# Eight expert-weight slots, and six groups' rows summed through DRAM rows

### What is the reference?

```python
# attention
x = x + ga * _L0_attn_ref(h, wq, wk, wv, wo)
h = _layernorm(x, axis=-1) * (1 + cb) + sb
# experts: T = 1024 tokens, E, K, H, I = 64, 6, 256, 176, CAP = 32
scores = softmax(x @ gate_w.T, axis=-1)
topk_w, topk_i = top_k(scores, K)
...
buf = zeros((E, CAP + 1, H)).at[flat_i, slot].set(x[token_ids])
g = einsum('ech,ehi->eci', buf, w_gate)
u = einsum('ech,ehi->eci', buf, w_up)
y = einsum('eci,eih->ech', silu(g) * u, w_down)
out_slots = y[flat_i, slot] * (flat_w * valid)[:, None]
y = out_slots.reshape(T, K, H).sum(axis=1)
shared = silu(h @ sw_gate) * (h @ sw_up) @ sw_down
x = x + gb * (y + shared)
```

### What does the change do?

- The ring has eight slots. The seventh and eighth lie in memory that attention, the shared expert and its weights used; the seventh is loaded after the sixth, the eighth once the tail of the last batch is done.
- For the first six groups `place` is not built. A 128x128 matrix (`same_s`) that says which slots of the group hold the same token sums them: two matmuls. VectorE copies the sums out, and GpSimd adds them to rows of a DRAM tensor of zeros (`rest_d`) by an indirect DMA with an add, one after the other. Slots whose token stands earlier in the group go to rows beyond the tokens.
- `same_s` is made from the tokens of the slots, stored to DRAM and read back to all partitions.
- In step 12 ScalarE waits for the six and issues the read of the 1024 rows; VectorE adds the parts of batches 1 and 3 to the accumulators, GpSimd those of batches 0 and 2 to `x_s`.
- The additions of a group come one step earlier than before, the order of the last ones differs, and the loops over groups are written out.

```diff
-RING = 6
+RING = 8
 ROW_BUFS = 6
 ROW = D + EXPERTS
-PEELED = GROUPS % RING
-ROUNDS = GROUPS // RING
+
+SPREAD = 6
+REST_STEP = 12
+REST_ROWS = T + 2 * P
...
+            if u < 6:
+                mem, at = ((slots, 0), (slots, SLOT), (rotation, 0), (slots, 2 * SLOT), (slots, 3 * SLOT), (slot_a, 0))[u]
+                base = mem[:, at:at + SLOT]
+                gu, wa, wb = base[:, 0:2 * n], base[0:IA, 2 * n:2 * n + PER * D], base[:, 2 * n + PER * D:SLOT]
+            elif u == 6:
+                gu, wa = slots[:, 4 * SLOT:4 * SLOT + 2 * n], swap_b[0:IA].rearrange("p r h s -> p (r h s)")
+                wb = slot_a[:, SLOT:SLOT + HALF * D]
+            else:
+                gu, wa = last_gu[:], last_wa[0:IA, :]
+                wb = swg_s[:].rearrange("p c n -> p (c n)")[:, 0:HALF * D]
+
+            return (gu.rearrange("p (m j c i) -> p m j c i", m=2, j=PER, c=DC),
+                    wa.rearrange("p (j d) -> p j d", j=PER), wb.rearrange("p (j d) -> p j d", j=HALF))
...
+        out_tmp = slots[:, TT * D:2 * TT * D].rearrange("p (b t d) -> p b t d", b=BATCH, t=BT)
+        rest = slots[:, 0:TT * D].rearrange("p (t d) -> p t d", t=TT)
...
+        summed = [*(swu_s[:].rearrange("p c n -> p (c n)")[:, i * D:(i + 1) * D] for i in range(2)),
+                  *(h_t[:, i] for i in range(2)), *(area[:, 5268 + i * D:5268 + (i + 1) * D] for i in range(3))]
...
+            sp.wait_ge(zero_ready, 1)
+            sp.dma_start(rest_d.rearrange("(t p) d -> p t d", p=P),
+                         zero_s[:].bitcast(F32).unsqueeze(1).to_broadcast([P, REST_ROWS // P, D])).then_inc(rest_zero, 16)
...
+            sp.wait_ge(*roped(BATCH - 1, 9))
+            load_slot(6, 6)
             for b in range(BATCH):
                 sp.dma_start(gb_all[:, b, :], mod_d[b, 3 * D:4 * D].partition_broadcast(P)).then_inc(in_gb, 16)
+            sp.wait_ge(tok_e_ready, 1)
+            sp.dma_start(tok_d, tok_e[:]).then_inc(tok_stored, 16)
+            sp.wait_ge(tok_stored, 16)
+            sp.dma_start(tok_row.rearrange("p g n -> p (g n)"),
+                         tok_d.rearrange("e s -> (e s)")[0:SPREAD * P].partition_broadcast(P)).then_inc(in_tok_row, 16)
+            sp.wait_ge(post_free, post_base(BATCH - 1) + len(AT_END))
+            load_slot(7, 7)
...
+            def scatter(g):
+
+                pool.wait_ge(sum_taken, g + 1)
+                need(pool, scattered, 16 * g)
+                if g == 0:
+                    pool.wait_ge(to_ready, 1)
+                    pool.wait_ge(rest_zero, 16)
+                nc.gpsimd.indirect_dma_start(
+                    rest_d, bass.IndirectOffsetOnAxis(row_to[:, g:g + 1], axis=0), summed[g], None,
+                    bounds_check=REST_ROWS - 1, oob_is_err=True, compute_op=ALU.add).then_inc(scattered, 16)
+
+            ahead = ROW_BUFS + 3
+            for g in range(ahead):
+                gather(g)
+            for s in range(SPREAD):
+                scatter(s)
+                for g in range(ahead, min(ahead + 2, GROUPS)):
+                    gather(g)
+                ahead = min(ahead + 2, GROUPS)
+            for g in range(ahead, GROUPS):
+                gather(g)
+
+            pool.wait_ge(rest_in, 16)
+            pool.wait_ge(in_gb, 16 * BATCH)
+            pool.wait_ge(post_done, BATCH - 1)
+            for i, b in enumerate(POOL_OUT):
+                part = rest[:, BT * b:BT * b + BT, :]
+                tiles = x_s[:, BT * b:BT * b + BT, :]
+                nc.gpsimd.tensor_tensor(part, part, gb_all[:, b, :].unsqueeze(1).to_broadcast([P, BT, D]), ALU.mult)\
+                  .then_inc(rest_step, 1)
+                pool.wait_ge(rest_step, 2 * i + 1)
+                nc.gpsimd.tensor_tensor(tiles, tiles, part, ALU.add).then_inc(rest_step, 1)
+
+            pool.wait_ge(rest_step, 2 * len(POOL_OUT))
...
+                if g == REST_STEP:
+                    act.wait_ge(scattered, 16 * SPREAD)
+                    nc.scalar.dma_start(rest, rest_d[0:T, :].rearrange("(t p) d -> p t d", p=P)).then_inc(rest_in, 16)
...
+            def same_tokens():
+
+                dve.wait_ge(in_tok_row, 16)
+                V.tensor_tensor(same_s, tok_row, tok[:, 0:SPREAD].unsqueeze(2).to_broadcast([P, SPREAD, P]),
+                                ALU.is_equal).then_inc(same_ready, 1)
+
+            def first_rows_of_tokens():
+                dve.wait_ge(same_ready, 1)
+                same.done(V.scalar_tensor_tensor(same_low, mask_s[:, 0].unsqueeze(1).to_broadcast([P, SPREAD, P]), -1.0,
+                                                 same_s.bitcast(F32), ALU.is_lt, ALU.mult))
+                same.done(V.tensor_scalar(dump, rank[:, 0:1], -1.0, float(2 * T + 1), ALU.mult, ALU.add))
+
+            def rows_to():
+
+                same.wait()
+                same.done(V.tensor_reduce(again, same_low, AX_X, ALU.max))
+                same.done(V.tensor_scalar(away, tok[:, 0:SPREAD], -1.0, dump, ALU.mult, ALU.add))
+                same.wait()
+                same.done(V.tensor_tensor(away, away, again, ALU.mult))
+                same.wait()
+                V.tensor_tensor(row_to[:], tok[:, 0:SPREAD], away, ALU.add).then_inc(to_ready, 1)
...
+                if 0 <= g - 2 < SPREAD:
+                    dve.wait_ge(back_done, g - 1)
+                    V.tensor_copy(summed[g - 2], y_bank[:, 0:D]).then_inc(sum_taken, 1)
+                if g == GROUPS - 1:
+
+                    dve.wait_ge(rest_in, 16)
+                    dve.wait_ge(back_done, g - 1)
+                    for b in REST_DVE:
+                        at = acc[b][:].rearrange("p (t d) -> p t d", t=BT)
+                        V.tensor_tensor(at, at, rest[:, BT * b:BT * b + BT, :], ALU.add).then_inc(rest_added, 1)
...
+                    if g - 1 >= SPREAD:
+                        if g - 1 < SPREAD + 2:
+                            dve.wait_ge(in_iota, 16)
+                        V.tensor_scalar(place[v][:], iota_s, tok[:, g - 1:g], None, ALU.is_equal)\
+                         .then_inc(place_ready, 1)
...
+                if back and g - 2 < SPREAD:
+                    pe.wait_ge(lo_ready, g - 1)
+                    pe.wait_ge(same_ready, 1)
+                    mm(y_bank[:, 0:D], same_s[:, g - 2], y_hi[g % 2][:], start=True, stop=False)
+                    mm(y_bank[:, 0:D], same_s[:, g - 2], y_lo[g % 2][:], start=False, stop=True)\
+                        .then_inc(back_done, 1)
+                elif back:
+
+                    pe.wait_ge(lo_ready, g - 1)
+                    pe.wait_ge(place_ready, g - 1 - SPREAD)
                     for b in range(BATCH if rows else BATCH // 2):
-                        last = add_rows((u + 1) % 2, b)
+                        if not rows and b in REST_DVE:
+                            pe.wait_ge(rest_added, REST_DVE.index(b) + 1)
+                        last = add_rows(g % 2, b)
...
+                    if 0 <= g - 2 < SPREAD:
+                        pe.wait_ge(sum_taken, g - 1)
+                    pe.wait_ge(in_wd[(g - 1) % RING], 48 * ((g - 1) // RING + 1))
...
+                group_step(g)
 
             even, odd = (GROUPS - 2) % 2, (GROUPS - 1) % 2
-            for b in range(BATCH // 2, BATCH):
-                last = add_rows(odd, b)
-            last.then_inc(back_done, 1)
-            pe.wait_ge(lo_ready, GROUPS - 1)
-            pe.wait_ge(place_ready, GROUPS - 1)
-            add_rows(even, 0)
-            add_rows(even, 1)
             add_rows(even, 2)
+            pe.wait_ge(rest_added, len(REST_DVE))
+            add_rows(even, 3)
             pe.wait_ge(lo_ready, GROUPS)
-            pe.wait_ge(place_ready, GROUPS)
-            add_rows(odd, 0).then_inc(acc_done, 1)
-            add_rows(odd, 1).then_inc(acc_done, 1)
-            add_rows(odd, 2).then_inc(acc_done, 1)
-            add_rows(even, 3)
-            add_rows(odd, 3).then_inc(acc_done, 1)
+            pe.wait_ge(place_ready, GROUPS - SPREAD)
+            for b in range(BATCH):
+                add_rows(odd, b).then_inc(acc_done, 1)
 
 
```

More of the change, by code:

```diff
@@ L44 @@
 POOL_OUT = [0, 2]
+REST_DVE = [1, 3]
 LOW_DVE = [1, 2, 3, 4, 5, 6, 7, 8, 9]
@@ L126, in slot @@
         def slot(u):
-            mem, at = ((slots, 0), (slots, SLOT), (rotation, 0), (slots, 2 * SLOT), (slots, 3 * SLOT), (slot_a, 0))[u]
-            base = mem[:, at:at + SLOT]
             n = PER * DC * INTER
[L132 to L136, removed]
+            if u < 6:
[10 more added lines that the diff above has]
+                    wa.rearrange("p (j d) -> p j d", j=PER), wb.rearrange("p (j d) -> p j d", j=HALF))
         with nc.sbuf_tensor("mixing", [P, 5120], F32R) as mixing:
@@ L176, in bass_adaln_attention_moe @@
         x_s = sb("x_s", [P, TT, D])
-        h_cur = sb("h_cur", [P, 2, DC, SEQ], F32R)
+        with nc.sbuf_tensor("h_cur", [P, 2, DC, SEQ], F32R) as h_cur:
+            pass
+        last_wa = sb("last_wa", [P, 2 * DC * SEQ])
         mod_s = sb("mod_s", [P, 4 * D])
@@ L186, in bass_adaln_attention_moe @@
```

(109 more changed lines are left out.)

4 lines of the change are left out of this document (removed).

### What did one profiled run look like?

One profiled execution on the slowest core, in us unless ns is written; L12 is line 12 of the kernel. 1 busy time (PEld: TensorE's weight loads), 2 busy tenths in 40 slices (PEclk: granted clock), 3 DMA queues, 4 the chain that ended last, 5 costly groups with the idle time before them and its releaser, 6 DMA issues.

```text
span 390.5 us, 7681 instructions
## 1 busy us (share of the span) xinstructions
PE 356.9 (91%) x2620; PEld 288.7 (74%) x2620; DVE 262.0 (67%) x554; ACT 218.7 (56%) x609; POOL 174.0 (45%) x158
## 2 busy tenths in 40 slices
PE   8869899898899999889999988699999799999993
PEld 4755678797798899778889977588876366666663
DVE  4794688758786865878686599867588744444434
ACT  3769978645977634597763559767211333333320
POOL 2558799634865243486424348744001732210002
PEclk9998999999999999999999999999999999999997
DMA  7990000100001001000000100596596799999943
GB/s 265 386 345 5 2 0 3 55 2 0 3 1 35 0 3 54 0 0 0 34 0 0 55 1 0 176 362 234 205 350 238 247 367 361 340 352 341 354 131 107
DMA packets 21043, 52.84 MB, mean 135 GB/s; under 512 B 3124, under 2 KB 10004, under 8 KB 21016
## 3 DMA queue, kind: packets, MB, share of 16 engines
q1 hardware_dynamic: 19288, 49.22, 36.5%
q0 software_dynamic: 768, 2.62, 2.0%
q10 hardware_dynamic: 960, 0.66, 0.6%
HBM read 50.11 MB, written 2.38 MB: 134 GB/s over the span
## 4 chain that ended last, share of the span: by engine, by line
PE 37%; DVE 21%; ACT 12%; POOL 11%; issue 9%; DMA 5%; SPq 4%; DVEq 0%; POOLq 0%; ACTq 0%
PE bank L1473 9%; ACT area L631 6%; PE bank L1391 5%; DMA rotation<-in_w_down_b 5%; PE bank L1674 4%; DVE mixing L934 3%; PE bank L1716 3%; PE bank L1458 2%; POOL area L514 2%; PE bank L1484 2%; POOL area L507 2%; DVE nmax L912 2%; PE bank L1492 2%; DVE split_s L940 2%; DVE area L899 2%
## 5 line engine op out<-in xcount | busy, mean ns | idle before, releaser
L1391 PE MATMUL bank<-h_cur,weights 128*128 128x256 f32 x456 | 61.1, 287 | 7.5 <-ACT rotation L594 6.9
L1391 PEld LDWEIGHTS bank<-h_cur,weights 128*128 128x128 f32 x456 | 56.7, 191 | 13.8 <-ACT rotation L594 8.7
L631 ACT ACTIVATE area<-bank,nmax 128x128 f32<-128x128 f32 (+1 forms) x128 | 52.2, 421 | 20.1 <-DVE nmax L912 19.4
L499 POOL TENSOR_TENSOR rotation<-rotation 128x512 f32<-128x512 f32 x24 | 32.4, 1350 | 49.2 <-ACT rotation L594 48.9
L514 POOL TENSOR_TENSOR area<-area,rinv 128x512 f32<-128x512 f32 x32 | 36.6, 1164 | 34.8 <-DVE rinv L918 34.8
L1473 PE MATMUL bank<-weights,split_s 128*128 128x256 f32 x384 | 50.2, 286 | 2.1 <-DVE split_s L940 1.9
L1473 PEld LDWEIGHTS bank<-weights,split_s 128*128 128x128 f32 x384 | 47.2, 191 | 4.4 <-issue 3.8
L899 DVE TENSOR_TENSOR area<-bank,rotation 128x512 f32<-128x512 f32 x40 | 27.1, 686 | 17.9 <-PE bank L1391 17.5
L1458 PE MATMUL bank<-mixing 128*128 128x512 f32 x144 | 37.4, 404 | 0.0
L912 DVE TENSOR_REDUCE nmax<-bank 128x2 f32<-128x512 f32 (+1 forms) x48 | 32.1, 681 | 7.4 <-PE bank L1429 7.2
L569 POOL DMA_INDIRECT area<-rows_d,tok_i x16 | 16.4, 1026 | 43.4 <-DVE w_slot L1272 22.4
(11 more groups left out here) (167 smaller groups left out, 679.6 us busy)
## 6 DMA issues: line engine op xcount, KB each, us to landing
slots<-in_w_gate SPq DMA_DIRECT2D x11, 704.0 KB, 10.4
slots<-in_w_up SPq DMA_DIRECT2D x11, 704.0 KB, 13.4
slots<-in_w_down_a SPq DMA_DIRECT2D x11, 512.0 KB, 12.6
slots<-in_w_down_b SPq DMA_DIRECT2D x22, 96.0 KB, 14.1
rotation<-in_w_gate SPq DMA_DIRECT2D x3, 704.0 KB, 11.2
rotation<-in_w_up SPq DMA_DIRECT2D x3, 704.0 KB, 14.4
slots<-in_wq SPq DMA_DIRECT2D x4, 512.0 KB, 10.0
slots<-in_wo SPq DMA_DIRECT2D x4, 512.0 KB, 10.9
```

The lines of the kernel that those rows point to most:

```text
L499: nc.gpsimd.tensor_tensor(swapped(r), swapped(r), sin.unsqueeze(1).to_broadcast([P, 2, SEQ]), ALU.mult).then_inc(sin_done, 1)
L631: last = nc.scalar.activation(dst[:, g % 2, h, :], scores[:, n * w:(n + 1) * w], ACT.Exp, bias=nmax[:, g % 2, col:col + 1], accum_out=psum ...
L1391: last = mm(dst[:, i * SEQ:(i + 1) * SEQ], by_feature(k)[:, u, c, h * HD:(h + 1) * HD], h_cur[:, v, c, :], start=(c == u == v == 0), stop= ...
```

### How fast was the old version?

| | |
|---|---|
| time, median of 3 runs | 393.79 us (393.4 to 394.54) |
| the profiled execution | 392.35 us, its span 390.5 us |
| PE busy | 356.9 us (91%) |
| DVE, ACT, POOL busy | 262.0, 218.7, 174.0 us |
| moved by DMA | 52.84 MB, mean 135 GB/s |
| granted clock | 0.99 |

### What was expected?

Two limits almost level, TensorE's 4.82 us steps and full DMA engines, with last weights near 376 us as before; ScalarE's wait for the scatters moves the end by likeliest 2 to 3 us: 396.0 us, 389.5 to 401.0.

### Did it help?

Change in run time: +5.3%.

| | before | after |
|---|---|---|
| time, median | 393.6 us (393.31 to 394.54, 4 runs) | 414.73 us (412.85 to 415.68, 4 runs) |
| ratio after / before | | 1.0527, 95% interval 1.0485 to 1.0568 |
| the profiled execution, its span | 392.35 us, 390.5 us | 412.85 us, 411.0 us |
| PE, DVE, ACT, POOL busy | 356.9, 262.0, 218.7, 174.0 us | 356.2, 265.9, 218.7, 190.3 us |
| moved by DMA | 52.84 MB | 56.43 MB |

The change costs 21.1 us. It takes 84 matmuls from TensorE (2620 to 2536), yet the busy time that the profile gives hardly falls. In part that is because some of what is left runs at half the clock.

What follows compares the result with a forecast made beforehand.

Steps and rivals of the forecast that it cites:

- slower as the likelier side: Whole kernel: chance 0.53 for slower by over 0.3%, against 0.32 for faster and 0.15 for within 0.3%.
- the row of scatters: Six serial scatters, 8 to 8.8 us each, end at 362 to 367 us; ScalarE waits at step 12; end moves 0 to 8.
- The lag of the additions: Additions in the group steps: the prediction counted only fewer matmuls and gave no cost for their coming a step earlier.
- What stands behind the wait: After ScalarE's wait at step 12: four steps of 4.8 us, with step 12's weights there at about 355 us.
- Weights of the last groups: End of the kernel: a shorter step alone buys little; the last weights land near 376 us, as before.
- 14 of 16 additions from six steps, some 10 us of TensorE: Six group steps lose 14 of 16 additions, 6 x 1.67 = 10 us of TensorE, but then wait for weights.
- The filled idle stretch: DMA engines from 300 to 308 us: the seventh slot's load can fill their idle share, 5 us won.
- The extra traffic: DMA: token broadcast, six scatters and the 1 MB read back add 2.2 to 3 MB, 6 to 8 us.
- The shorter end: Behind the last weights: fewer additions than the present 24, of 3.14 us, may give back 1 to 2 us.

### Why was the prediction wrong?

The prediction was 396.0 us, with slower as the likelier side; the kernel took 414.73 us, 5.3% more than before. The direction was right, and one of the causes. The rise was nine times the one forecast. Two steps failed: the longer way round that the shorter lag of the additions makes was put at nothing, and the row of scatters, rightly named as the risk, was mis-sized.

The main cause of the measured outcome is these two dependencies, not the work or the traffic. One is the row of six scatters, each of which waits for the one before it, and for all of which ScalarE waits in step 12. The last landed at 374.5 us; ScalarE had stood ready for 9.3 us. With the wait and the read of the rows moved to SyncE the kernel took 404.6 us, 10.1 less by the medians and 8.5 by the two traces. The other is that the 16 additions of a group now run one step behind its down matmuls and not two. This makes such a step 5.95 us instead of 4.81: 9.1 us over the eight steps from the one to group 8 on. With this shorter lag alone, the kernel before took 410.1 us instead of 392.9. A start of the groups 4.7 us later is the third part, and what the steps to groups 1 to 7 win by having two matmuls for 16, 1.5 us, goes against it.

The parts overlap. With two weight loads held back the groups started earlier and group 11 came 2.0 us earlier, but the last scatter did not, and the time stayed at 415.2 us: what was won ahead of step 12 was lost in ScalarE's wait. In the same way, of the lag only the three steps behind the wait add to the time (3 x 1.14 = 3.4 us). An estimate from these steps for the old lag with ScalarE's wait left in is thus some 411 us; it was not run. Either dependency, with the late start, was enough to leave the forecast range of 389.5 to 401.0 us: the lag by measurement (404.6 us without ScalarE's wait), the row by this estimate.

Point by point:

- **The lag of the additions was put at nothing (a step that failed).** The diff turns the wait for `lo_ready`, the low part of a down result, from g - 2 to g - 1, and the prediction speaks only of fewer matmuls. TensorE then needs, in each step, what VectorE finishes only after that step's tanh: a ring of tanh 0.33, hidden values 0.41, one-hot matrix 0.61, `y_lo` 0.49, additions 2.18, transposes 0.22, gate and up 1.36 us and some gaps, 5.95 us in all. Before, TensorE was busy without a gap (10.00 of 10 us between 340 and 350 us). With the old lag back for ten groups (and the read on SyncE) the steps were 4.81 us again.
- **The row of scatters: right mechanism, mis-sized (the other step that failed).** It was put at 8 to 8.8 us each, from 314 to 362 or 367 us. It ran from 320.3 to 374.5. The most of the 7.5 us beyond 367 is its start: group 0 was late, and the first scatter is behind the preparation of its row numbers on VectorE, done at about 318, and behind a gather on GpSimd. The scatters follow each other 8.8 to 10.3 us apart, because a landing is 8.0 us in the median and up to 9.5, and GpSimd's gathers and its issue come between. As long as all six add to rows of the same tensor, the waits between them are needed: by the Trainium skill, "DMA: Bandwidth & Descriptors", section "Rules for kernel authors", an accumulating DMA reads its destination and writes it later, and another write to the same bytes in between is lost, so the earlier one's semaphore must be waited for. No run here overlapped them, and none gave them tensors of their own.
- **What stands behind the wait.** It was put at four steps of 4.8 us. There were one at half clock (gate and up in 2.58 us instead of 1.36, the granted clock at 0.50) and then steps of 5.95: 18.6 us for three, where the kernel before took 14.4. (The weights of step 12 were put at 355 us, three groups of 6.3 us before 376; that is 357. ScalarE had come to step 12 at 365.2 us, so it makes no difference.)
- **"Weights of the last groups decide".** Not tested. No run reached the last groups earlier than the kernel before did, so none shows what a faster TensorE would meet. The rows fit the prediction, though: the queue was full to about 375 us before and after, and before the change the chain ran through one of the last loads, for which TensorE waited 0.4 us (start us, us, what):

```profile
357.78 17.77 DMA rotation<-in_w_down_b
375.54 0.14 issue
375.68 0.64 PE bank L1726 x8
```

  After the change the last loads, issued up to 359.3 us, took 16.9 to 17.8 us, so they landed near 376 us as forecast. A gain of several us in the steps would probably have met them; that is an estimate. What the runs do show is that this limit did not make the kernel slower: TensorE did not wait for weights in any step after the change, nor with the old lag and one scatter.
- **"14 of 16 additions from six steps, some 10 us of TensorE".** The matmuls went, but a step with two of them takes 4.24 us, not 4.82 less 1.67. These steps also stand under a ring: the two matmuls wait for `y_lo` (0.8 us of gap in front of them at 329.5 and 333.8 us), which needs the down matmuls just done. Over groups 1 to 7 the change won 1.46 us.
- **The filled idle stretch was booked as a gain of 5 us.** It cost time at the start of the groups, and no gain from it was seen at the last weights. While the DMA engines idled, the last scores were stored and the first rows gathered fast. With slot 6's load in that stretch the store took 8.65 us instead of 6.5 and the first gather was issued at 303.5 us instead of 300.8; TensorE idled, fell to half clock, and group 0's tanh came at 311.16 instead of 306.42. Of these 4.7 us, 0.5 came from attention and 1.2 from the half clock. Holding the loads of slots 6 and 7 back until the first transposes brought it to 309.36 at once, though the time stayed at 415.2 us, since the scatters' last landing did not move.
- **The extra traffic** was put at 2.2 to 3 MB, 6 to 8 us (at 343 GB/s it is 6.5 to 8.8). The page has 3.59 MB more, of which 1.31 are the zeros, written at 71 us in attention. That leaves 2.3 MB, the low end.
- **The shorter end** was put at 1 to 2 us won. It is 0.75 us, from group 15's tanh to the end of the span (15.17 and 14.42 us).

What bounds the kernel after is thus found twice over. Take away ScalarE's wait, and the short lag and the late start are left: 404.6 us. Take away the lag as well, and the row of scatters comes back as VectorE's wait in step 15, where the read of the rows arrived at 383.5 us: 402.0 us. Only with the old lag and a single scatter (the sums of five groups left out) was the kernel at 397.05 us, 4.3 above the kernel before. That rest is the late start and the read of the 1024 rows, which took 18.9 us to land among the weights, less the shorter steps. It was not taken apart further by a run.

### What carries over to other kernels?

Before the work that a change removes is counted, every wait that it moves by a step should be looked up: go around the ring of engines that the new wait closes, in each engine's program order, and add up its times, because a lag that seems idle may be what lets TensorE run without gaps. A read-modify-write DMA per step makes a serial row with its own length (number times landing under load), and the engine whose queue carries the wait for its end should be one that has nothing else to do. A full DMA queue is not yet what bounds a step: ask how long the consumer has waited for it, and how soon it would if it got faster. And an idle stretch of the DMA engines may be what small, urgent transfers live on.

### What did the runs show of the hardware that was not expected?

- A small or middling transfer among weight loads is late by far more than its own size. The read of 1 MB landed in 5.4 us when the weights were nearly through (issued at 374.5 us) and in 18.9 us when issued at 360.4 among them, on ScalarE's queue, which carried nothing else then; on SyncE's queue it was 17.9 us. So a queue of its own was of no visible help here.
- An indirect scatter of 128 rows of 1 KB with an add landed in 8.0 us where a gather of 128 rows of 1.25 KB took 7.0 among the same loads, and took GpSimd 1.6 us instead of 1.0.
- TensorE's granted clock fell to 0.50 (1.2 GHz) after it had idled some 3.7 us waiting for the first gather, and again in the wait at step 12; the 16 gate and up matmuls then took 2.6 us instead of 1.36.
